# Two raw weight buffers per piece in a mixture of experts, and a combine moved to the end of a lap

**Profile.** The page is one execution under the profiler, slowest core; times in us unless marked ns, Lnnn a source line. Parts: engine busy times, 40 slices in busy tenths (PEclk is TensorE's granted clock), DMA queues, the critical chain, the costliest instruction groups (busy, mean ns, idle before and its releaser), DMA issues. The chain is left out here.

```text
span 5041.1 us, 91136 instructions
## 1 busy us (share of the span) xinstructions
PE 3996.9 (79%) x27942; PEld 3463.6 (69%) x27942; DVE 3000.2 (60%) x7805; ACT 2511.2 (50%) x7418; POOL 701.9 (14%) x844
## 2 busy tenths in 40 slices
PE   0399999999999979989989992378666416999988
PEld 0388888888888856666666661377644316999978
DVE  6577677777777745566566562255444575466655
ACT  0277777777777745555555551244322102344432
POOL 0000000000000000010000004311255305200024
PEclk9999999999999979999999996699877658999999
DMA  2700000000000000000000001344311002133323
GB/s 63 213 1 0 0 0 0 0 0 0 0 0 0 0 9 0 0 0 0 0 0 0 0 0 45 104 146 146 111 28 28 14 0 57 48 115 120 117 82 90
DMA packets 124737, 193.66 MB, mean 38 GB/s; under 512 B 20115, under 2 KB 93748, under 8 KB 123650
## 3 DMA queue, kind: packets, MB, share of 16 engines
q1 hardware_dynamic: 87618, 100.76, 6.5%
q0 software_dynamic: 35168, 91.62, 6.3%
q10 hardware_dynamic: 1888, 0.54, 0.1%
HBM read 123.64 MB, written 65.80 MB: 38 GB/s over the span
## 5 line engine op out<-in xcount | busy, mean ns | idle before, releaser
L472 ACT ACTIVATE attn_prob<-ring,attn_neg_max 96x288 f32<-96x288 f32 x777 | 377.2, 490 | 358.5 <-DVE attn_neg_max L516 357.2
L472 ACT ACTIVATE lat_prob<-lring,lat_neg_max 96x96 f32<-96x96 f32 (+2 forms) x789 | 325.2, 414 | 412.9 <-DVE lat_neg_max L516 398.9
L131 PE MATMUL lring<-lk_t,lq_t 128*96 128x96 f32 (+2 forms) x1578 | 384.3, 365 | 3.1 <-ACT lat_prob L472 1.4
L481 ACT ACTIVATE attn_prob<-attn_prob,attn_inv_sum 96x288 f32<-96x288 f32 x774 | 355.9, 528 | 0.2 <-DVE attn_inv_sum L523 0.2
L516 DVE TENSOR_REDUCE lat_neg_max<-lring 96x1 f32<-96x96 f32 (+2 forms) x789 | 262.0, 350 | 155.5 <-PE lring L419 153.3
L124 PE MATMUL ring<-k_t,q_t 128*96 128x288 f32 x777 | 264.7, 341 | 83.4 <-DVE k_t L943 63.9
L516 DVE TENSOR_REDUCE attn_neg_max<-ring 96x1 f32<-96x288 f32 x777 | 305.6, 443 | 10.6 <-PE ring L126 7.5
L448 PE MATMUL lat_p_o<-lat_prob_t,lv 96*32 96x288 f32 (+2 forms) x1566 | 307.7, 333 | 0.0
L119 DVE TENSOR_TENSOR ex_w<-ex_raw,ex_w 128x1024 fp32r<-128x1024 f32 x112 | 136.8, 1222 | 266.4 <-ACT ex_w L115 263.9
L119 DVE TENSOR_TENSOR attn_prob_t<-attn_p_t,attn_prob_t 96x864 fp32r<-96x864 f32 x258 | 270.5, 1049 | 35.9 <-ACT attn_prob_t L115 33.8
L1641 ACT ACTIVATE ex_act<-ex_p_g 128x384 f32<-128x384 f32 (+1 forms) x256 | 123.7, 483 | 278.5 <-PE ex_p_u L126 189.0
(11 more groups left out here) (394 smaller groups left out, 12642.0 us busy)
## 6 DMA issues: line engine op xcount, KB each, us to landing
ex_raw<-in_L_ffn_ew POOLq DMA_DIRECT2D x48, 512.0 KB, 4.2
xs<-zero_rows SPq DMA_DIRECT2D x20, 640.0 KB, 8.6
ex_x<-xs SPq DMA_DIRECT2D x32, 384.0 KB, 5.3
ys<-ex_y SPq DMA_DIRECT2D x32, 384.0 KB, 5.1
ex_x<-xs SPq DMA_DIRECT2D x32, 360.0 KB, 5.2
ys<-ex_y SPq DMA_DIRECT2D x32, 360.0 KB, 4.4
sh_x<-rows SPq DMA_DIRECT2D x32, 288.0 KB, 3.6
h<-h SPq DMA_DIRECT2D x4, 1152.0 KB, 13.2
```

The costliest lines, as they stand in the source:

```text
L131: return matmul3(pe, out, lhs, rhs, start, stop) if isinstance(lhs, tuple) else pe.matmul(out, lhs, rhs, start=start, stop=stop)
L472: act.activation(self.prob[:, hd % 2, j, 0:n], self.ring[u % len(self.ring)][0:TR, 0:n], ACT.Exp, bias=self.neg_max[:, hd % 2, j:j + 1], a ...
L481: act.activation(p, p, ACT.Copy, scale=self.inv_sum[:, hd % 2, j:j + 1]).then_inc(self.scaled.sem, 1)
```

**Starting point.**

| | before |
|---|---|
| median time of 3 runs | 5043.92 us |
| the profiled execution | 5042.7 us, its span 5041.1 us |
| TensorE (PE) busy | 3996.9 us, 79% |
| VectorE (DVE) busy | 3000.2 us, 60% |
| ScalarE (ACT) busy | 2511.2 us, 50% |
| GpSimd (POOL) busy | 701.9 us, 14% |

**Task.**

```python
# first mixture: 8 experts, two per token, softmax gates
hid = jax.nn.silu(jnp.einsum('td,edh->teh', t, w1))       # w1: 8 x 256 x 512
ye  = jnp.einsum('teh,ehd->ted', hid, w2)                 # w2: 8 x 512 x 256
out = jnp.einsum('te,ted->td', combine, ye)
...
# second mixture: 16 routed experts with a capacity of 720 tokens, and 2 shared ones
idxs, ys = jax.vmap(per_expert)(jnp.arange(n_experts), ew1, ew3, ew2)
out = jnp.zeros_like(flat).at[idxs.reshape(-1)].add(ys.reshape(-1, Dx))
shared = jax.vmap(lambda w1, w3, w2: (silu(flat @ w1) * (flat @ w3)) @ w2)(sw1, sw3, sw2)
out = out + shared.mean(0)
```

**Patch.** The first mixture gets four raw buffers in place of two (`n_raw=4`), so that each piece has one for even and one for odd chunks, and a semaphore for each of them. Its loader waits until both buffers of a chunk are free, copies the row indices, and issues both loads. The other mixtures get the same split semaphores with their numbers of buffers unchanged. In the second shared expert the adding of the routed results moves behind the second pair of hidden columns of the next chunk, to the end of the lap.

```diff
-        self.raw_in = [Tally(sem(f"{name}_raw_in{p}"), 32) for p in self.pieces]
+        self.raw_in = [[Tally(sem(f"{name}_raw_in{p}_{u}"), 16) for u in range(2)] for p in self.pieces]
...
-        self.w_low = [Tally(sem(f"{name}_w_low{p}"), 2, 1) for p in self.pieces]
+        self.w_low = [Tally(sem(f"{name}_w_low{p}"), 2, 2) for p in self.pieces]
...
     def w_high_part(self, act, b, s, p):
-        act.wait_ge(self.raw_in[p].sem, self.raw_in[p].now(b, 16 * (s + 1)))
+        t = self.raw_in[p][s % 2]
+        act.wait_ge(t.sem, t.now(b, 16 * (s // 2 + 1)))
...
-    def dve_program(self, dve, out):
+    def dve_program(self, dve, out, end=None):
...
             out(b, i, 2)
             if up:
                 self.dve_pair(dve, b, i + 1, 2)
+            if end:
+                end(b, i)
...
-        ex = Experts(nc, sem, sb2, pb2, "ex0", R, NC // 2, 1, False)
+        ex = Experts(nc, sem, sb2, pb2, "ex0", R, NC // 2, 1, False, n_raw=4)
...
                 def load(b, s):
 
+                    for p in ex.pieces:
+                        ex.raw_free(pool, b, s, p)
+                    pool.sem_inc(rseen, 1)
                     pool.tensor_copy(w_row_now[:, s:s + 1], w_row[:, bass.ds(b * 2 + s, 1)]).then_inc(row_copied.sem, 1)
                     pool.wait_ge(row_copied.sem, row_copied.now(b, s + 1))
+                    pool.sem_inc(rseen, 1)
                     for p in ex.pieces:
-                        ex.raw_free(pool, b, s, p)
-                        pool.sem_inc(rseen, 1)
-                        pool.indirect_dma_start(ex.raw[p][:, :], None, weights[p],
+                        pool.indirect_dma_start(ex.raw_of(s, p), None, weights[p],
                                                 bass.IndirectOffsetOnAxis(ap=w_row_now[:, s:s + 1], axis=0))\
-                            .then_inc(ex.raw_in[p].sem, 16)
+                            .then_inc(ex.raw_in[p][s % 2].sem, 16)
...
                 def result(b, i, j):
                     ex.dve_add(dve, b, i, j, h[:, slot(b * 2 + i, j)], 0.5)
-                    if cb and j == NJ - 1:
-                        dve.wait_ge(ex.y_done.sem, ex.y_done.now(b, 3 * i + 3))
-                        at = lambda tally, n: b * (2 * tally.per) + (tally.per * i + n)
-                        cb.dve_add(dve, at, lambda j: h[:, slot(b * 2 + i, j)], lambda c, j: weight[:, c, slot(b * 2 + i, j)])
-
-                ex.dve_program(dve, result)
+
+                def routed(b, i):
+                    dve.wait_ge(ex.y_done.sem, ex.y_done.now(b, 3 * i + 3))
+                    at = lambda tally, n: b * (2 * tally.per) + (tally.per * i + n)
+                    cb.dve_add(dve, at, lambda j: h[:, slot(b * 2 + i, j)], lambda c, j: weight[:, c, slot(b * 2 + i, j)])
+
+                ex.dve_program(dve, result, routed if cb else None)
```

More of the change, by code:

```diff
@@ L1986, in _ @@
                 for p in ex.pieces:
-                    pool.wait_ge(ex.raw_in[p].sem, ex.raw_in[p].now(ex.turns, 0))
+                    for t in ex.raw_in[p]:
+                        pool.wait_ge(t.sem, t.now(ex.turns, 0))
             @block.scalar
@@ L2277, in _ @@
                 for p, name in enumerate(("sw1", "sw3", "sw2")):
-                    sp.dma_start(ex.raw_of(0, p), A["L1_ffn_" + name][e].rearrange("p k n -> p (k n)")).then_inc(ex.raw_in[p].sem, 16)
+                    sp.dma_start(ex.raw_of(0, p), A["L1_ffn_" + name][e].rearrange("p k n -> p (k n)")).then_inc(ex.raw_in[p][0].sem, 16)
                 def store(b, i):
```

**After the run.** Run time stayed within half a per cent, up by 0.21%.

The changed kernel takes 5052.19 us (median of 17 runs, 5047.52 to 5067.81) against 5042.53 us (17 runs) for the kernel before in the same measurement: a ratio of 1.0021 with a 95% interval of [1.0013, 1.0029]. It is a little slower, where 4999 us was forecast. The profiled execution spans 5047.8 us against 5041.1 us.

A forecast was written before the change was run, and what follows sets the result against it. The prediction took closed rings as the bound: weight loads in the first mixture, gathers in the second shared expert. About 43 us and 2 us, together 45 us, off 5044 us gave 4999 us, range 4968 to 5024 us.

The forecast's parts named there:

- the term for that stage: Second shared expert: combining moves out of the way of the up products, but the gather ring stays; 2 us gained.
- The ring of gathers: Second shared expert: next batch's gathers start only when combining ends; 6.98 us issues plus 5.44 us landing and combining, 12.42 us.
- a ring of weight loads: First mixture: issue, landing, split and release set the pace, not TensorE; lap 12.67 us falling to 11.3, about 43 us gained.
- the load that was issued ahead of the urgent one: First mixture: with it gone, release to urgent issue takes 1.32 us where 2.27 us went by, 0.95 us saved a lap.
- a quicker start of the copy of the row indices: First mixture: copy follows its release faster than an indirect load does, raising the saving from 0.95 to 1.4 us a lap.
- the time from the copy's start to the urgent issue: First mixture, GpSimd: copy of 0.49 us, then straight to the first piece's issue, 1.32 us from the copy's start.
- The way to the other side that the prediction named: First mixture: back-to-back loads land 2 us later, lap 0.6 us longer, kernel 5062 us; chance of slower 0.04.

**Why the prediction was wrong.**

- **The main cause of the measured outcome** is a wait that the prediction did not look for, in the second shared expert. There the change moved the adding of the routed results to the lap's end, and with it the store of the lap's output, which waits for the adding. SP issues its transfers in the order of its program: the next activation load, whose buffer was free, stood behind that store. TensorE waited 33.4 us in 9 laps for it, a lap grew from 12.4 to about 16.8 us, and by the traces this stage lost 60 us, more than the 53 us that the kernel had gained up to there. With that load issued ahead of the store, and everything else of the change kept, the kernel took 4986.58 us in place of 5052.19 us, and the wait was gone.
- **The step that failed** is the term for that stage. The prediction said that the gathers for the next batch still start only when the adding ends, a ring of 12.42 us a lap: "That ring stays, so I count 2 us there". That the ring gets no shorter was right: with the load ahead of the store a lap was 12.1 to 12.2 us, and the move of the adding gained nothing (4986.58 us with it, 4984.44 us with the adding in its old place and the loads as early). But the prediction took the ring for a ceiling too, and did not ask who else waits for the adding. The store does, and the load behind it. Both could be read in the trace of before, with the turning of the load's rows by TensorE:

```profile
4900.91 0.33 SPq L2283 DMA_DIRECT2D out_h<-h  x1
4901.48 0.54 SPq L1596 DMA_DIRECT2D sh_x<-rows  x1
...
4907.51 0.66 PE L1605 MATMUL sh_p_x<-ident,sh_x 96*128 96x96 f32 x6
```

  The load starts 0.57 us after the store, and TensorE wants its rows 6.0 us after the load's start; these loads landed in 3.7 to 4.2 us. So there was room for a delay of some 2 us in the lap. After the change TensorE waited for the landing in every lap.
- **The ring of gathers was level with TensorE, not ahead of it.** That its parts add up to the lap (6.98 us of issues and the 5.44 us of GpSimd's idle time behind them) says nothing of what sets the pace: the idle time also holds whatever VectorE waits for. In the trace of before, TensorE waited for VectorE in every lap, and VectorE hardly for gathers (4870 to 5010 us: us in total, times, longest):

```profile
PE sh_p_g L124 <- DVE sh_act L1657: 12.1, 11, 1.4
...
DVE h L1860 <- DMA cb_g<-ys,gather_slot: 1.1, 3, 0.5
```

  The chain that ended last goes through the gathers in only two of the laps between 4863 and 5000 us. The ring itself, seen with the adding moved and the loads early, takes 12.1 us, 0.3 us less than the lap of before. No run changed the ring alone.
- **The first mixture** was argued rightly and sized a little low. The prediction had a ring of weight loads there: GpSimd issues a load, ScalarE and VectorE split it into a high and a low part, and that frees the buffer for the next issue. It expected the ring to shrink by the load that was issued ahead of the urgent one, 0.95 us, and by a quicker start of the copy of the row indices, 1.4 us together. The mean lap fell from 12.68 to 10.98 us, 1.7 us, and not to 11.3 us. From the end of the second low half to the urgent issue it now takes 1.22 us; before it took 3.08 us (3402.72 to 3405.80), from the end of this row:

```profile
3401.50 1.22 DVE L119 TENSOR_TENSOR ex_w<-ex_raw,ex_w 128x1024 fp32r<-128x1024 f32 x1
```

  Of these 1.86 us, 0.95 us are the load ahead, 0.58 us the time from the release to GpSimd's first instruction (0.81 to 0.23 us), and 0.33 us the time from the copy's start to the urgent issue (1.32 to 0.99 us), which the prediction took as unchanged. In the two laps shown the load landed 0.43 us later (6.24 against 5.81 us from issue to split); by the means of the laps it is under 0.2 us. With the mixture's part alone the kernel was 56 us faster, where 43 us were forecast for it.
- **The way to the other side that the prediction named**, weight loads that land 2 us later back to back, was the wrong one: the landing came less than half a us later and the lap still became shorter. The kernel came out slower by the other part of the change.
- **How the 60 us divide.** From its first instruction in the second shared expert to the end, TensorE is busy 206.2 of 273.8 us after the change and 184.4 of 213.8 us before, with 1440 instructions each. So 38 us are more idle time and 22 us are slower products, at a mean granted clock of 0.87 in place of 0.97. Windows of one lap from store to store show the same, before and after (window, us, busy time of PE, PEld, DVE, ACT, POOL, each with its instructions, granted clock, DMA share, GB/s):

```profile
4900.91:4913.39 12.48, 11.35 (x90) 11.14 (x90) 8.05 (x20) 4.00 (x10) 5.68 (x7) 1.00 0.34 95
```

```profile
4934.85:4951.48 16.63, 12.95 (x93) 12.72 (x92) 7.67 (x19) 3.95 (x10) 5.47 (x7) 0.90 0.25 71
```

  In this lap TensorE is idle 3.7 us where it was 1.1 us, and its own work takes 1.6 us longer. No run changed the one without the other; that the clock follows from the wait is read from the order of the rows, and from its being at 1.00 (4810 to 4950 us) in the run with the load ahead of the store.

**What to carry to other kernels.**

When work moves within a lap, list everything that waits for its end, and on the engine that issues transfers everything that stands behind such a waiter in its program: here a store that became ready late held back a load that was ready long before, and a lap of 12.4 us became one of 16.8 us. Issue loads for later laps ahead of the store of this one, where the buffers allow it. A ring that cannot get shorter says nothing of how long the lap may get. And read a change of two parts by stages: here a total that moved by 0.2% hid 53 us won and 60 us lost.

**What the hardware showed beside that.**

In the changed kernel's second shared expert TensorE fell to its lower clock once in the lap read. It had been idle for 3.69 us when it turned the activations at 4939.76 us. From 4941.3 to 4944.3 us its granted clock was 0.50, which is 1.2 GHz, and from 4944.6 to 4951.4 us 1.00, which is 2.4 GHz. Products of 128 x 288 started 0.24 us apart in the slow stretch (4942.40, 4942.64, 4942.88 in the chain), against 0.13 us in a lap before the change (4899.80, 4899.93). So here the wait in each lap cost more than its own length.

The copy of the row indices on GpSimd took 0.49 to 0.50 us in 27 of 32 laps before the change, right behind a load's issue, and 0.18 us in 31 of 32 laps after it, where it follows a wait. The place behind an issue does not explain it alone: before the change four early copies stood there too (3210.16, 3219.76, 3238.45 and 3252.44 us) and took 0.19 to 0.21 us. Why was not tried.
